# Attention on one core: scores and exponentials by single heads in three banks, maxima by pairs of neighbouring banks

**Trace summary.** How to read it: one execution, slowest core, us unless ns; L and a number is a source line. 1 busy time by engine, 2 the same in 40 slices (tenths; PEclk the granted TensorE clock), 3 DMA queues, 4 the chain that set the end, 5 groups by cost and what they waited for, 6 DMA issues and landing times.

```text
span 1014.7 us, 15887 instructions
## 1 busy us (share of the span) xinstructions
PE 824.3 (81%) x5248; PEld 483.8 (48%) x5248; DVE 666.4 (66%) x1615; ACT 505.2 (50%) x793; POOL 375.5 (37%) x437
## 2 busy tenths in 40 slices
PE   2779789999899777974699999999977499998800
PEld 1345233333476554632244444444534388988700
DVE  3895767777347778696988888888454533346523
ACT  2233166676644786351146666666654156665500
POOL 7677300000007545675122221222117773065065
PEclk9989689999979999997789999999979599999955
DMA  5106925232432343137647666685006799799553
GB/s 150 25 32 123 199 54 78 42 56 28 135 108 80 110 131 100 40 124 140 110 63 160 142 138 114 122 159 146 2 1 257 296 298 286 242 302 283 176 165 103
DMA packets 133216, 135.01 MB, mean 133 GB/s; under 512 B 13936, under 2 KB 116624, under 8 KB 131984
## 3 DMA queue, kind: packets, MB, share of 16 engines
q1 hardware_dynamic: 124032, 107.77, 42.5%
q0 software_dynamic: 9104, 26.23, 8.8%
HBM read 74.03 MB, written 65.82 MB: 138 GB/s over the span
## 4 chain that ended last, share of the span: by engine, by line
PE 53%; DVE 12%; POOL 12%; DMA 8%; issue 7%; ACT 4%; SPq 4%; DVEq 0%; POOLq 0%; ACTq 0%
PE ps L1658 10%; PE ps L1680 9%; PE ps L1641 8%; PE ps L1596 6%; PE ps L1607 5%; POOL sorted_x L814 4%; DMA ks<-k_parts 3%; POOL sorted_x L787 3%; POOL oN L870 3%; PE ps L1583 3%; SPq L517 2%; PE ps L1668 2%; PE ps L1714 2%; DVE mA L930 2%; PE ps L1685 1%
## 5 line engine op out<-in xcount | busy, mean ns | idle before, releaser
L1333 ACT ACTIVATE arena<-ps 128x1024 f32<-128x1024 f32 (+5 forms) x288 | 240.8, 881 | 162.3 <-PE ps L1641 161.0
L1680 PE MATMUL ps<-ks,arena 96*128 96x307 bf16 (+4 forms) x640 | 183.8, 337 | 28.8 <-DMA ks<-k_parts 19.3
L1641 PE MATMUL ps<-arena,ks 97*128 97x512 bf16 (+5 forms) x576 | 154.8, 354 | 5.1 <-DMA arena<-mT 4.9
L930 DVE TENSOR_REDUCE mA<-ps 128x1 f32<-128x512 f32 (+3 forms) x216 | 135.4, 666 | 29.1 <-PE ps L1685 20.2
L1658 PE MATMUL ps<-arena 128*32 128x512 f32 (+5 forms) x1152 | 135.0, 541 | 1.6 <-POOL arena L756 0.5
L1680 PEld LDWEIGHTS ps<-ks,arena 96*128 96x128 bf16 x640 | 57.6, 99 | 155.3 <-issue 48.0
L930 DVE TENSOR_REDUCE mbf<-ps 128x1 bf16<-128x307 f32 x256 | 103.5, 472 | 25.3 <-PE ps L1680 24.7
L1263 DVE COPY tail<-wbig 128x512 f32 x128 | 55.6, 435 | 82.4 <-issue 49.2
L870 POOL DMA_INDIRECT oN<-sorted_y,wk_sb x64 | 62.0, 969 | 95.8 <-DMA sorted_y<-tail 67.1
L754 POOL TENSOR_TENSOR post<-eps 128x1 f32<-128x1 f32 x64 | 12.4, 194 | 195.2 <-ACT arena L1333 195.2
L1596 PE MATMUL ps<-tail 128*128 128x128 f32 x512 | 69.7, 280 | 8.5 <-ACT tail L1532 5.0
(11 more groups left out here) (223 smaller groups left out, 1405.4 us busy)
## 6 DMA issues: line engine op xcount, KB each, us to landing
ks<-sorted_x SPq DMA_DIRECT2D x64, 256.0 KB, 3.9
sorted_y<-tail SPq DMA_DIRECT2D x64, 256.0 KB, 3.1
sorted_x<-wk_sb SPq DMA_DIRECT2D x10, 1280.0 KB, 9.1
arena<-q_parts SPq DMA_DIRECT2D x96, 128.0 KB, 5.3
wbig<-in_e_w SPq DMA_DIRECT2D x8, 1024.0 KB
q_parts<-arena SPq DMA_DIRECT2D x16, 384.0 KB, 3.0
ks<-k_parts SPq DMA_DIRECT2D x48, 128.0 KB, 7.6
sorted_x<-wk_sb SPq DMA_DIRECT2D x2, 1792.0 KB, 11.6
```

Of the source, the lines that this page charges most:

```text
L930: nc.vector.tensor_reduce(o, ps[:, bank, 0:per * w].rearrange("p (j k) -> p j k", j=per), AX.X, ALU.max).then_inc(free[bank], 1)
L1333: nc.scalar.activation(pT[0:n, g % 2, 2 * pair:2 * pair + 2, 0:w], ps[0:n, 2 * pair:2 * pair + 2, 0:w], ACT.Exp).then_inc(p_in[layer], 1)
L1641: mm = pe.matmul(ps[0:n, 2 * pair + j, 0:w], ks[0:QROWS + 1, a, hd, c * chunk:c * chunk + n], qs[0:QROWS + 1, a, hd, qh * QW + q0:qh * QW ...
L1680: mm = pe.matmul(ps[:, bank, j * w:(j + 1) * w], qs[0:QROWS, a, hd + j, qt * P:(qt + 1) * P], ks[0:QROWS, a, hd + j, k0:k0 + w], start=(j ...
```

**Timings so far.**

| | before |
|---|---|
| time, median of 3 runs | 1020.32 us (1019.45 to 1020.88) |
| profiled execution: own time, span | 1016.43 us, 1014.7 us |
| mean granted clock of TensorE | 0.916 |
| busy: TensorE, weight loads | 824.3 us (81%), 483.8 us (48%) |
| busy: VectorE, ScalarE, GpSimd | 666.4 us (66%), 505.2 us (50%), 375.5 us (37%) |
| exponentials, line 1333 | 288 instructions, 240.8 us |
| reductions to maxima, line 930 | 256 in layer 0, 103.5 us; 304 in layer 1, 135.4 + 53.7 us |
| scores for maxima (line 1680), for exponentials (line 1641), values (line 1658) | 183.8 us, 154.8 us, 135.0 us |

**Task.**

```python
# layer 0: 16 heads of 16, keys cut to the 307 most important tokens of a batch
scores = jnp.einsum('bhqd,bhkd->bhqk', Q, K) / math.sqrt(hd)
scores = jnp.where(sparse_mask[:, None, None, :] == 0, -jnp.inf, scores)
out = jnp.einsum('bhqk,bhkd->bhqd', jax.nn.softmax(scores, axis=-1), V)
# layer 1: 16 heads of 16, causal, 1024 keys
att = jnp.einsum('bhqd,bhkd->bhqk', q, k) * SCALE
att = jnp.where(causal[None, None], att, -jnp.inf)
y = jnp.einsum('bhqk,bhkd->bhqd', jax.nn.softmax(att, axis=-1), v)
```

**Change tried.** The scores of a group go to banks 0, 1 and 7 in rotation, one head to a bank, and one exponential takes one head. TensorE may write the scores of head k once the exponential of head k - 3 is done. A step of maxima fills two neighbouring banks, (4, 5) or (2, 3), with heads hd and hd + 2 (where several heads share a bank, with two heads in each), and VectorE reduces both banks with one instruction. Maxrows and turns rotate through single banks 4, 5, 2, 3; TensorE waits, for every step, for the last releases of all banks that it takes. The order has five slots to a group where it had three: four heads, and the values. The maxima run 12 and 13 slots ahead where they ran 7 and 8.

```diff
@@ -67,8 +67,8 @@
             self.exps = [(qh, c, n, 0, QW) for qh in range(2) for c, (_, n) in enumerate(KCH)]
-            self.maxes = [(qt, 0, TOPK, h, 1) for qt in range(S // P) for h in range(G4)]
-            self.ahead = 7
+            self.maxes = [(qt, 0, TOPK, h, 1) for qt in range(S // P) for h in range(2)]
+            self.ahead = 12
         else:
@@ -80,9 +80,9 @@
                     w = min(QW, (qt + 1) * P - k0)
-                    per = min(G4, QW // w)
-                    self.maxes += [(qt, k0, w, h, per) for h in range(0, G4, per)]
-            self.ahead = 8
+                    per = min(2, QW // w)
+                    self.maxes += [(qt, k0, w, h, per) for h in range(0, 2, per)]
+            self.ahead = 13
         self.ne, self.nm = len(self.exps), len(self.maxes)
@@ -91,7 +91,7 @@
 
-        span = 3 * self.ne
+        span = (G4 + 1) * self.ne
         maxima = sorted([((v - 1) * span - self.ahead + i * span / self.nm, ("max", v, i))
@@ -105,15 +105,19 @@
                     rest.append(("turn", u, 0))
-                for k, part in enumerate(([("scores", u, g, 0)], [("scores", u, g, 1)], rest)):
-                    slot = span * u + 3 * g + k
+                for k, part in enumerate([[("scores", u, g, hd)] for hd in range(G4)] + [rest]):
+                    slot = span * u + (G4 + 1) * g + k
                     seq += part + [m for at, m in maxima if slot <= at < slot + 1]
...
           "sup", "sdn", "pt", "pu", "pd", "ytr", "lat", "pc", "vv", "fmax")
-RING, WIDE = (4, 5, 7), (4, 5, 7, 0, 1, 2, 3, 6)
+RING, WIDE = (4, 5, 2, 3), (4, 5, 7, 0, 1, 2, 3, 6)
+PAIRED = ("max", "fmax")
+PARTNER = {4: 5, 2: 3, 0: 1, 6: 7}
+RING2, WIDE2 = (4, 2), (4, 2, 0, 6)
+SCORES = (0, 1, 7)
 
@@ -203,23 +207,28 @@
         self.plan, self.all, self.where, self.count = plan, [], {}, {}
-        k = 0
-        for ring, seq in parts:
-            cursor = 0
+        k, released = 0, {}
+        for ring, ring2, seq in parts:
+            cursor = [0, 0]
             for s in seq:
...
                 if s[0] in RINGED:
-                    bank = ring[cursor % len(ring)]
-                    cursor += 1
-                    at = (k, bank, self.count.get(bank, 0))
+                    two = s[0] in PAIRED
+                    turns = ring2 if two else ring
+                    bank = turns[cursor[two] % len(turns)]
+                    cursor[two] += 1
+                    banks = (bank, PARTNER[bank]) if two else (bank,)
+                    at = (k, bank, self.count.get(bank, 0), tuple(sorted({released[x] for x in banks if x in released})))
                     self.count[bank] = at[2] + 1
+                    for x in banks:
+                        released[x] = (bank, at[2] + 1)
                     k += 1
...
 
-        _, bank, use = self.where[step]
+        bank, use = self.where[step][1:3]
         return bank, use + 1
@@ -461,8 +470,9 @@
         seq0 = weave(seq0, seq0.index(("scores", NU - 1, 0, 0)), 1, project_steps(0))
-        STEPS = [Steps(PLANS[0], [(RING, seq0), (WIDE, middle())]),
-                 Steps(PLANS[1], [(RING, seq1), (WIDE, [("left",)] + project_steps(1)), ((0, 1), route_steps(1))])]
+        STEPS = [Steps(PLANS[0], [(RING, RING2, seq0), (WIDE, WIDE2, middle())]),
+                 Steps(PLANS[1], [(RING, RING2, seq1), (WIDE, WIDE2, [("left",)] + project_steps(1)),
+                                   ((0, 1), WIDE2, route_steps(1))])]
         NPC0 = 12
@@ -748,7 +758,7 @@
 
-                    pool.wait_ge(p_in[layer], 2 * ne * u + 2 * g + 2)
+                    pool.wait_ge(p_in[layer], G4 * (ne * u + g) + G4)
                     pool.wait_ge(p_cut[layer], len(cuts) * u + cuts.index(g) + 1)
@@ -924,11 +934,16 @@
                     if of == 0:
-                        o = mbf[:, v % 2, hd:hd + per, qt]
+                        o = mbf[:, v % 2, :, qt]
                     else:
-                        o = mA[:, v % 2, hd:hd + per, qt] if k0 == 0 else mB[:, v % 2, hd:hd + per, qt - 4]
-                    nc.vector.tensor_reduce(o, ps[:, bank, 0:per * w].rearrange("p (j k) -> p j k", j=per),
-                                            AX.X, ALU.max).then_inc(free[bank], 1)
+                        o = mA[:, v % 2, :, qt] if k0 == 0 else mB[:, v % 2, :, qt - 4]
+                    o = o.rearrange("p (b j) -> p b j", b=2)
+                    two = ps[:, bank:bank + 2, 0:per * w]
+                    if per == 1:
+                        o = o[:, :, hd]
+                    else:
+                        two = two.rearrange("p b (j k) -> p b j k", j=per)
+                    nc.vector.tensor_reduce(o, two, AX.X, ALU.max).then_inc(free[bank], 1)
                     if i < nm - 1:
@@ -1324,15 +1339,15 @@
 
-                def probs(u, g, pair):
+                def probs(u, g, hd):
                     qh, c, n, q0, w = plan.exps[g]
-                    k = 2 * g + pair
-                    act.wait_ge(st_mm[layer], 2 * ne * u + k + 1)
-                    if pair == 0:
+                    k = G4 * (ne * u + g) + hd
+                    act.wait_ge(st_mm[layer], k + 1)
+                    if hd == 0:
                         act.wait_ge(p_free[layer], ne * u + g + 1)
-                    nc.scalar.activation(pT[0:n, g % 2, 2 * pair:2 * pair + 2, 0:w],
-                                         ps[0:n, 2 * pair:2 * pair + 2, 0:w], ACT.Exp).then_inc(p_in[layer], 1)
-                    if pair == 1:
+                    nc.scalar.activation(pT[0:n, g % 2, hd, 0:w], ps[0:n, SCORES[k % 3], 0:w], ACT.Exp)\
+                      .then_inc(p_in[layer], 1)
+                    if hd == G4 - 1:
                         if g == 0 and u > 0:
@@ -1623,25 +1638,21 @@
                 def ring_bank(at):
-                    _, bank, use = at
-                    if use:
-                        pe.wait_ge(free[bank], use)
-                    return bank
-
-                def scores(u, g, pair):
+                    for b, n in at[3]:
+                        pe.wait_ge(free[b], n)
+                    return at[1]
+
+                def scores(u, g, hd):
 
                     qh, c, n, q0, w = plan.exps[g]
-                    a, k = u % 3, 2 * g + pair
-                    if k == 0:
+                    a, k = u % 3, G4 * (ne * u + g) + hd
+                    if g == 0 and hd == 0:
                         pe.wait_ge(mrow_in[layer][a], 16 * (u // 3) + 16)
-                    if u or k >= 2:
-                        pe.wait_ge(p_in[layer], 2 * ne * u + k - 1)
-                    for j in range(2):
-                        hd = 2 * pair + j
-                        mm = pe.matmul(ps[0:n, 2 * pair + j, 0:w], ks[0:QROWS + 1, a, hd, c * chunk:c * chunk + n],
-                                       qs[0:QROWS + 1, a, hd, qh * QW + q0:qh * QW + q0 + w],
-                                       start=True, stop=True)
-                    mm.then_inc(st_mm[layer], 1)
+                    if k >= 3:
+                        pe.wait_ge(p_in[layer], k - 2)
+                    pe.matmul(ps[0:n, SCORES[k % 3], 0:w], ks[0:QROWS + 1, a, hd, c * chunk:c * chunk + n],
+                              qs[0:QROWS + 1, a, hd, qh * QW + q0:qh * QW + q0 + w],
+                              start=True, stop=True).then_inc(st_mm[layer], 1)
 
@@ -1649,7 +1660,7 @@
                         pe.wait_ge(vst_in[layer], u + 1)
-                    pe.wait_ge(p_in[layer], 2 * ne * u + 2 * g + 2)
+                    pe.wait_ge(p_in[layer], G4 * (ne * u + g) + G4)
                     if g in cuts:
@@ -1677,13 +1688,16 @@
                     for j in range(per):
-                        mm = pe.matmul(ps[:, bank, j * w:(j + 1) * w], qs[0:QROWS, a, hd + j, qt * P:(qt + 1) * P],
-                                       ks[0:QROWS, a, hd + j, k0:k0 + w], start=(j == 0),
-                                       stop=not diagonal, skip_group_check=True)
+                        for i2, b in enumerate((bank, PARTNER[bank])):
+                            at2 = 2 * i2 + hd + j
+                            mm = pe.matmul(ps[:, b, j * w:(j + 1) * w], qs[0:QROWS, a, at2, qt * P:(qt + 1) * P],
+                                           ks[0:QROWS, a, at2, k0:k0 + w], start=(j == 0),
+                                           stop=not diagonal, skip_group_check=True)
                     if diagonal:
                         for j in range(per):
-                            mm = pe.matmul(ps[:, bank, (j + 1) * w - P:(j + 1) * w], identb[:], causal[:],
-                                           start=False, stop=True, skip_group_check=True)
+                            for b in (bank, PARTNER[bank]):
+                                mm = pe.matmul(ps[:, b, (j + 1) * w - P:(j + 1) * w], identb[:], causal[:],
+                                               start=False, stop=True, skip_group_check=True)
                     mm.then_inc(mx_mm[layer], 1)
@@ -1873,7 +1887,7 @@
                     elif what == "left":
```

(2 more changed lines are left out.)

**After the run.** Change in run time: +4.7%.

The changed kernel takes 1068.55 us (median of 4 runs, 1063.74 to 1074.75) where the kernel before takes 1020.60 us (1019.45 to 1022.57): a ratio of 1.0471, 95% interval 1.0409 to 1.0533. It is 48 us slower; 7 us faster was forecast. The profiled execution of the changed kernel took 1063.74 us, the fastest of the four, with a span of 1062.0 us.

What follows compares the result with a forecast made beforehand. TensorE was taken to set the pace in both attention stretches. From 1020.3 us, 13 us of gains off and 6 us of losses added gave 1013.3 us, in a range of 1002 to 1027.

Steps and rivals of the forecast that it cites:

- a gain of 13 us: Both layers: 8 us in layer 0, 2 us in layer 1 and 3 us from the first unit's maxima come back.
- The pace: Both attention stretches: TensorE sets the pace, busy 24.30 of 25 us in layer 0 and 193.53 of 195 in layer 1.
- The saving on VectorE: Reductions of both layers: 272 fewer, at about 0.18 us fixed each, take 48 us off VectorE's busy time.
- The 8 us that TensorE was to win back in layer 0: Layer 0's attention: a quarter of about 30 us of weight-load waits for VectorE comes back, 8 us.
- The meeting of turns and pairs: Attention groups: turns may land in a pair still being reduced; 2 us lost, together with the fourth head's wait.
- The first unit's maxima: First unit: its maxima, run ahead of the exponentials, give a gain of 3 us.
- The fourth head's wait: Each group: the fourth head's scores wait for the first head's exponential; 2 us lost, together with turns meeting pairs.
- strongest way to a slower kernel: All 144 groups: TensorE stands 0.15 us for an exponential or pair, 22 us, giving 1033 us; chance of slower 0.28.
- The split exponentials: ScalarE, both layers: a split costs about 0.17 us, 288 times, 49 us, with room beside TensorE except in last units.
- the last units: Last unit of each layer, without maxima to fill TensorE: 36 exponential splits, 6 us, of which 4 us counted as loss.

**Why the prediction was wrong.**

**The main cause.** Joining the maxima in pairs cost 28.5 of the 48.0 us: with each step of maxima in one bank and one reduction again, and all else as changed, the kernel took 1040.08 us instead of 1068.55. In the profiles layer 1's steady stretch fell from 214.7 to 202.2 us and its start from 46.9 to 35.4. The forecast had the pairs down as a gain of 13 us and a part of a 2 us loss.

**The pace.** The forecast took TensorE as full in both attention stretches, and that was right: 147.83 us busy of 149.0 in five units of layer 1. It follows that less work on VectorE can bring little, while any new wait of TensorE is paid in full. The forecast drew the first conclusion and priced the second far too low.

**The saving on VectorE: mis-sized.** The forecast took the fixed part of a reduction as 0.18 us, from the durations at 384 and 512 elements, and counted 48 us of VectorE; the records show 20.5 us less (292.6 to 272.1). The 0.18 us is in each record, but successive reductions overlap in it. What counts is the step from one start to the next: the length of a run without breaks, less its last record, shared out. In the timeline of the kernel before, five reductions of 307 elements take 2.01 us (one record: 0.47) and three of 512 take 1.89 us (0.69):

```profile
211.04 2.01 DVE L930 TENSOR_REDUCE mbf<-ps 128x1 bf16<-128x307 f32 x5
```

```profile
545.97 1.89 DVE L930 TENSOR_REDUCE mA<-ps 128x1 f32<-128x512 f32 x3 [0.63 <-PE ps L1680]
```

and in that of the changed kernel two pairs of 614 take 1.51 us (0.80), two of 1024 take 2.36 us (1.22):

```profile
199.87 1.51 DVE L946 TENSOR_REDUCE mbf<-ps 128x2 bf16<-128x614 f32 x2 [0.77 <-PE ps L1693]
```

```profile
622.37 2.36 DVE L946 TENSOR_REDUCE mA<-ps 128x2 f32<-128x1024 f32 x2 [0.21 <-PE ps L1693]
```

That is 0.385 us a reduction against 0.71 us a pair in layer 0, and 0.60 against 1.14 us in layer 1: a pair saves about 0.06 us where reductions follow one another, a third of what was counted. The Trainium skill, in "Perfetto Trace Analysis", section "Optimizing Scalar/DVE Operations", puts the fixed overhead of a VectorE instruction on PSUM at about 125 ns of engine time, and at about twice that in the profiled latency, since the half for the write's acknowledgement overlaps with the next instruction. This case agrees on the overlap (0.47 us in the record, 0.385 from start to start) and not on the size, where the measured 0.06 us decides. The 8 us that TensorE was to win back in layer 0 had been read from weight loads that waited behind running matmuls; its matmuls waited for VectorE nowhere in that stretch. So 10 of the 13 us of gain, in the steady stretches, had no source, and none was seen.

**The meeting of turns and pairs: the step that failed.** The forecast named it ("turns may land in a pair still being reduced") and gave it 2 us together with the wait of the fourth head. It is one of the two ways found in which pairs cost time; the other is the first unit, below. Banks 2 to 5 serve the pairs in one rotation and the maxrows and turns in another, so that a maxrow or turn asks for a bank of the pair just filled, or the next maxima ask for the pair that holds a turn. TensorE takes its steps in order and stands. Counted in the kernel's order of steps, 20 of layer 0's 24 maxrows and turns meet a pair in one of these ways, and 22 of layer 1's; with one rotation for both, 2 in each. With that one rotation, a unit of layer 1 fell from 32.3 to 30.6 us (29.8 before the change) and one of layer 0 from 20.2 to about 19.1 (18.6 before), and the waits for VectorE at these steps from 9.8 to 1.4 us in five units. Of the stretch in layer 1, 9.7 of the 14.8 us lost came back. (As a whole that kernel took 1061.01 us against 1068.55, a difference that lies within the noise.) In layer 0 the meeting explains about half: of the 7.4 us that TensorE stood in four units 3.5 were for VectorE, and none with one rotation; 3.8 were for keys that came late by DMA, 0.6 before, and why they come late stays open. One such meeting, with the maxrow, in the timeline of the changed kernel (start, duration, engine; idle before):

```profile
628.41 0.68 DVE L946 TENSOR_REDUCE mA<-ps 128x4 f32<-128x512 f32 x1
629.21 0.09 PEld L1706 LDWEIGHTS ps<-identb,mbf 128*32 128x32 bf16 x1 [1.34 <-DVE mbf L956]
629.24 0.22 PE L1706 MATMUL ps<-identb,mbf 128*32 128x128 bf16 x1 [1.05 <-DVE mA L946]
```

The pair filled last had to be reduced before the maxrow could enter one of its banks: TensorE stood for 1.05 us.

**The first unit's maxima: wrong sign.** A gain of 3 us was forecast; at the start of layer 1 10.6 us were lost (36.3 to 46.9 us from the first reduction to the first exponential), and in layer 0 nothing changed (131.3 to 131.7). Ahead of layer 1 the latent projections stand between the maxima, four steps of maxima to one of theirs, and a step now holds twice the work. In the timeline of the changed kernel the latent product (line 1858) waits 3.55 us for a run of four pairs:

```profile
499.81 4.61 DVE L946 TENSOR_REDUCE mA<-ps 128x2 f32<-128x1024 f32 x4
...
504.56 2.05 PE L1858 MATMUL ps<-arena,wh_sb 128*128 128x512 f32 x2 [3.55 <-DVE mA L946]
...
510.18 6.77 SPq L518 DMA_DIRECT2D k_parts<-arena  x2
...
533.09 0.59 PE L1693 MATMUL ps<-ks,arena 96*128 96x128 bf16 x4 [7.90 <-DMA ks<-k_parts]
```

The keys, stored from 510.18 us on, are stored 16.4 us behind the first reduction, where the kernel before issues that store 10.1 us behind it (487.86 against 477.75). The loads of the next unit's keys come behind that store (from 517 us on), and TensorE then waits 7.90 us for them, where the kernel before waited 4.58:

```profile
507.64 0.58 PE L1680 MATMUL ps<-ks,arena 96*128 96x128 bf16 x4 [4.58 <-DMA ks<-k_parts]
```

In all, matmuls of the latent projections (lines 1858 and 1867) in the changed kernel waited 8.3 us for reductions there, against 0.3 before. With two steps of pairs there instead of four the stage took 41.2 us, with single banks 35.4.

**The fourth head's wait: small, as forecast.** With the values product moved ahead of the fourth head in layer 0, a unit took 20.1 us instead of 20.3; with single-head scores and single-bank maxima a unit of layer 1 took 30.2, against 29.8 before. The forecast's strongest way to a slower kernel was put at 22 us, from 0.15 us in each group "for an exponential or a pair"; measured at full clock it was 0.27 us a group in layer 0 (1.6 us in 6 groups, keys included) and 0.21 in layer 1 (2.5 us in 12), there 2.1 of the 2.5 us for the pair.

**The split exponentials: half of the size, and the last units stay open.** The forecast put a split of one exponential into two at 0.17 us; 288 splits added 22.5 us of busy ScalarE, 0.08 each, as the records of exponentials overlap too (576 of 529 ns lie in 263.3 us). The last units were to lose 4 us together. Layer 1's lost 7.5 us at much the same granted clock (0.87 before, 0.89 changed), and its matmul waits grew by as much, from 6.7 to 14.2 us: 2.6 of these are for exponentials, the rest for VectorE, nearly all in the projection steps woven in. With the maxima undone the stage was no shorter (61.6 us), with the projection steps put between pairs of heads hardly (58.9 and 60.3), but the granted clock was lower in these three (0.81, 0.83 and 0.83); what in the change makes these waits stays open. In layer 0 the last unit with the stage behind it lost 7.8 us (225.6 to 233.4), and 5.8 with the maxima undone; the granted clock over the two was 0.94 before and 0.90 after.

**The sum, and the clock.** Of 48.0 us the pairs took 28.5, as undoing them showed. The 19.5 us that stay with single heads lie, by the profile of that kernel, in the last units and in layer 0's steady stretch (131.5 us, with 22 us at half clock). The forecast had no term for the clock, and it is a rival for these 19.5 us that no run excludes: the mean granted clock was 0.916 before, 0.907 with the change and 0.895 with the maxima undone. As an estimate from these figures and the spans, TensorE ran 170, 198 and 218 us at half clock; the 48 us that the last has more than the first hold at most 24 us of loss, so the clock could account for most of what single heads seem to cost. It does not account for the pairs: the kernel without them was the faster one with more of its time at half clock.

**What to carry to other kernels.**

What joining two instructions saves shows in the step from one start to the next, and not in the durations: read it from a run of them in the timeline. Waits of weight loads behind running matmuls are no time to win back. Steps that take one bank and steps that take two are better sent through one rotation, so that a step asks for what was filled longest ago; and where an order counts steps, every constant of it has to be weighed again when the steps change size. Compare stages only with their granted clock beside them. Where TensorE is full, a coarser hand-over to an engine that has room was a cost without a return; the Trainium skill has the counterpart in "Perfetto Trace Analysis", "Optimizing Scalar/DVE Operations": if VectorE isn't saturated but leaves gaps on other engines, breaking its instructions up may help, and here single banks gave 28.5 us back.

**What the runs showed of the hardware.**

The granted clock of TensorE was at half for very different times in layer 0. In every profile it went to half at 108 to 111 us, where the attention's matmuls begin, and came back at 134.0 us in the kernel before, at 134.6 in the changed one and at 136 to 162 in the six others. In four of the six it fell again within the steady stretch, where in the kernel before it did not. With only the maxrow later, and the same matmuls (columns as in the windows above):

```profile
140.00:150.00 10.00, 10.00 (x35) 2.94 (x33) 4.51 (x6) 4.59 (x10) 0.00 (x0) 0.50 0.00 0
...
160.00:170.00 10.00, 8.58 (x56) 3.36 (x48) 6.26 (x10) 6.96 (x14) 0.51 (x1) 1.00 0.74 102
...
180.00:190.00 10.00, 10.00 (x37) 3.40 (x35) 4.05 (x6) 4.93 (x10) 0.51 (x1) 0.50 0.08 22
...
200.00:210.00 10.00, 8.54 (x57) 3.63 (x57) 6.43 (x12) 6.38 (x13) 0.00 (x0) 1.00 0.02 3
```

At half clock 35 to 37 matmuls pass in 10 us, at full clock 56 to 57. Units at half clock in part took 24.6 to 26.7 us there, against 20.0 to 21.2. By the trace's record of the clock, units 1 to 7 of layer 0 had 2.6 us at half clock before and 2.9 us in the changed kernel's profile, but 19 to 47 us in the six experiments. What sets it off was not tested. Gaps of TensorE alone do not settle it: in the changed kernel's profile it was busy 73.55 of 80.90 us of that stretch, and the clock stayed full. The profile may also show the changed kernel at its best: its four runs of 1063.74, 1066.02, 1071.08 and 1074.75 us had mean granted clocks of 0.907, 0.906, 0.901 and 0.888.
